# Windowed attention: value products per 64-query block in halves of TensorE's columns, one normalisation per 128 queries and 16 heads

## The diff under test

A value product now takes the 64 queries of one block as weights (par 0 or 1), and writes them to the lower or the upper 64 partitions of PSUM; it moves the 17 columns of that block's window alone. A unit has 48 matmuls instead of 24, which alternate between the two halves of the array's columns within each pass. All 16 heads of a tile share one PSUM bank, and the banks 6 and 7 alternate by tile instead of by half of the heads. VectorE normalises once per tile, with one reciprocal of 128x16 and one multiplication of 128x256, instead of twice with a reciprocal of 128x8 and two multiplications of 64x128. TensorE waits for the normalisation two tiles back, at the first unit of a tile.

```diff
--- before.py
+++ after.py
@@ -114,7 +114,7 @@
         rs2 = sb("rs2", [P, TP])
         mhalf = sb("mhalf", [P, TP])
         epst = sb("epst", [P, TP])
-        rden = sb("rden", [P, 2, HH])
+        rden = sb("rden", [P, 2, H])
         lg = sb("lg", [P, TP, E])
         lmx = sb("lmx", [P, TP])
         ls = sb("ls", [P, TP, E])
@@ -528,15 +528,17 @@
                 pe.wait_ge(s_pl[u % 2], TP * i + u // 2 + 1)
                 if u == 0:
                     pe.wait_ge(n_v2, 32 * (i + 1))
-                if u == 1:
+                if u == 2:
                     pe.wait_ge(s_ml, 2 * (i + 1))
-                if u >= 2:
-                    pe.wait_ge(s_a, 2 * TP * i + u - 1)
+                if u >= 4 and half == 0:
+                    pe.wait_ge(s_a, TP * i + c - 1)
                 for hh in range(HH):
+                    h = HH * half + hh
                     for n, (a, b) in enumerate(PASSES):
-                        mm = pe.matmul(ps[:, 6 + half, hh * 2 * V1:(hh + 1) * 2 * V1],
-                                       pr[:, u % 3, a, hh * P:(hh + 1) * P], vv[:, b, :, c, HH * half + hh, :],
-                                       start=n == 0, stop=n == 2)
+                        for par in range(2):
+                            mm = pe.matmul(ps[par * BLK:(par + 1) * BLK, 6 + c % 2, h * V1:(h + 1) * V1],
+                                           pr[:, u % 3, a, hh * P + par * BLK:hh * P + (par + 1) * BLK],
+                                           vv[:, b, par, c, h, :], start=n == 0, stop=n == 2)
                 mm.then_inc(s_av, 1)
 
             def output_projection(i):
@@ -605,7 +607,7 @@
                 if more:
                     for k in range(KC):
                         ctx_transposes(i + 1, k)
-                pe.wait_ge(s_a, 2 * TP * (i + 1))
+                pe.wait_ge(s_a, TP * (i + 1))
                 for k in range(KC):
                     transpose(2 + k, att, k, s_at)
                 if more:
@@ -986,20 +988,14 @@
                 low(vv[:, 1, 1, 2 * q:2 * q + 2, :, 0:DK], ps[:, 6 + q, :].rearrange("p (t h d) -> p t h d", t=2, h=H),
                     vv[:, 0, 1, 2 * q:2 * q + 2, :, 0:DK], s_vh, 2 * i + q + 1, s_vl)
 
-            def normalise_att(i, u):
-                c, half = divmod(u, 2)
-                o = ps[:, 6 + half, 0:HH * 2 * V1].rearrange("p (h r v) -> p h r v", h=HH, r=2)
-                dve.wait_ge(s_av, 2 * TP * i + u + 1)
-
-                dve.reciprocal(rden[:, half, :], o[:, :, 1, DK]).then_inc(s_rd, 1)
-                dve.wait_ge(s_rd, 2 * TP * i + u + 1)
-                for r in range(2):
-                    rows = slice(r * BLK, (r + 1) * BLK)
-                    a = dve.tensor_tensor(
-                        att[rows, c, half * P:(half + 1) * P].rearrange("p (h d) -> p h d", h=HH),
-                        o[rows, :, r, 0:DK],
-                        rden[rows, half, :].unsqueeze(2).to_broadcast([BLK, HH, DK]), ALU.mult)
-                a.then_inc(s_a, 1)
+            def normalise_att(i, c):
+                o = ps[:, 6 + c % 2, 0:H * V1].rearrange("p (h v) -> p h v", h=H)
+                dve.wait_ge(s_av, 2 * TP * i + 2 * c + 2)
+
+                dve.reciprocal(rden[:, c % 2, :], o[:, :, DK]).then_inc(s_rd, 1)
+                dve.wait_ge(s_rd, TP * i + c + 1)
+                dve.tensor_tensor(att[:, c, :].rearrange("p (h d) -> p h d", h=H), o[:, :, 0:DK],
+                                  rden[:, c % 2, :].unsqueeze(2).to_broadcast([P, H, DK]), ALU.mult).then_inc(s_a, 1)
 
             def max_low(i, half):
                 cols = slice(half * 2 * P, (half + 1) * 2 * P)
@@ -1040,13 +1036,13 @@
                 for u in range(2 * TP):
                     if u % 2:
                         probs_low(i, u)
-                    if u >= 1:
-                        normalise_att(i, u - 1)
+                    if u >= 2 and u % 2 == 0:
+                        normalise_att(i, u // 2 - 1)
                     if more and u == 0:
                         norm_statistics(i + 1)
                     if with_experts and u in (1, 2, 4, 5):
                         experts(i - 1, 2, (1, 2, 4, 5).index(u))
-                normalise_att(i, 2 * TP - 1)
+                normalise_att(i, TP - 1)
                 if more:
                     first_norm(i + 1)
                 for k in range(KC):
```

## The computation

```python
def _L0_xattn_ref(query, key, value, Wq, bq, Wk, bk, Wv, bv, Wo, bo):
    N_HEADS, D_K, WINDOW = 16, 16, 64
    q, k, v = proj(query, Wq, bq), proj(key, Wk, bk), proj(value, Wv, bv)   # (b, head, s, 16)
    scores = jnp.einsum('bhqd,bhkd->bhqk', q, k) / np.sqrt(D_K)
    keep = (jnp.abs(i - j) <= WINDOW) & (j <= i)
    scores = jnp.where(keep[None, None], scores, -jnp.inf)
    attn = jax.nn.softmax(scores, axis=-1)
    out = jnp.einsum('bhqk,bhkd->bhqd', attn, v)
    return out.transpose(0, 2, 1, 3).reshape(b, s, D_MODEL) @ Wo.T + bo
...
x = x + tanh(g_xattn[0]) * _L0_xattn_ref(_layernorm(x), ctx_1024, ctx_1024, ...)
x = x + tanh(g_ffn[0]) * _L0_ffn_ref(_layernorm(x), gate_w, gate_b, expert_w, expert_b)   # top 2 of 8 experts
```

## Baseline

| what | value |
|---|---|
| median of 3 runs | 516.59 us (516.12 to 516.78) |
| profiled execution | 518.67 us, its span 516.9 us |
| mean granted TensorE clock | 0.947 |
| TensorE matmuls busy | 438.5 us (85%), 6552 matmuls |
| VectorE busy | 402.4 us (78%), 920 instructions |
| ScalarE busy | 279.6 us (54%) |
| GpSimd busy | 267.7 us (52%) |
| value products L537: matmuls / weight loads | 49.8 / 45.2 us, 1536 each |
| normalising multiplications L998 | 36.9 us, 128 of 289 ns |
| chain that ended last, by line | L478 (experts) 23%, L1234 (low part on GpSimd) 8%, L537 5% |

### Profiler output for the unedited kernel

The page is one execution under the profiler, slowest core; times in us unless marked ns, Lnnn a source line. Parts: engine busy times, 40 slices in busy tenths (PEclk is TensorE's granted clock), DMA queues, the critical chain, the costliest instruction groups (busy, mean ns, idle before and its releaser), DMA issues.

```text
span 516.9 us, 16313 instructions
## 1 busy us (share of the span) xinstructions
PE 438.5 (85%) x6552; PEld 275.7 (53%) x6552; DVE 402.4 (78%) x920; ACT 279.6 (54%) x474; POOL 267.7 (52%) x230
## 2 busy tenths in 40 slices
PE   3557698898979897998979897998989898996697
PEld 2345675466635564566635564566536564564343
DVE  3858788779876988778886988788886998676645
ACT  4435834496427843496427752596428752593240
POOL 3011601487147934586147934496157934494274
PEclk9998779999989998999989998999989998997889
DMA  6582007310632008120632018110722027000001
GB/s 165 189 211 87 5 5 180 84 54 14 148 94 84 10 22 221 28 76 13 156 85 84 10 46 197 50 54 13 170 70 87 7 61 184 15 12 22 1 10 42
DMA packets 38141, 39.63 MB, mean 77 GB/s; under 512 B 4409, under 2 KB 34017, under 8 KB 38113
## 3 DMA queue, kind: packets, MB, share of 16 engines
q1 hardware_dynamic: 37264, 39.24, 28.1%
q10 hardware_dynamic: 848, 0.00, 0.1%
HBM read 11.69 MB, written 4.19 MB: 31 GB/s over the span
## 4 chain that ended last, share of the span: by engine, by line
PE 41%; DVE 16%; POOL 14%; DMA 9%; ACT 7%; SPq 6%; issue 6%; POOLq 0%; DVEq 0%; ACTq 0%
PE ps L478 23%; POOL pr L1234 8%; DMA q_op<-qs 8%; PE ps L537 5%; PE ps L497 4%; SPq L297 4%; PE ps L381 4%; POOL e_in L1217 3%; PE ps L521 3%; DVE st L908 2%; DVE res L1062 2%; SPq L282 2%; DVE mx L930 2%; DVE pr L864 2%; ACT cT L684 1%
## 5 line engine op out<-in xcount | busy, mean ns | idle before, releaser
L478 PE MATMUL ps<-eT,y2T 128*128 128x512 f16 x768 | 195.6, 396 | 1.8 <-DVE ls L942 0.8
L478 PEld LDWEIGHTS ps<-eT,y2T 128*128 128x128 f16 x768 | 69.9, 101 | 78.1 <-issue 13.9
L719 ACT ACTIVATE e_in<-ps,gs 128x256 f32<-128x256 f32 x184 | 75.2, 467 | 50.1 <-PE ps L478 49.8
L1234 POOL TENSOR_TENSOR pr<-pf,pr 128x1024 f16<-128x1024 f32 x32 | 69.5, 2172 | 35.6 <-ACT pf L754 35.6
L930 DVE TENSOR_REDUCE mx<-ps 128x4 f32<-128x384 f32 x128 | 63.2, 547 | 11.2 <-PE ps L497 11.0
L537 PE MATMUL ps<-vv,pr 128*128 128x34 f16 x1536 | 49.8, 180 | 24.3 <-POOL pr L1234 20.3
L751 ACT ACTIVATE pr<-ps 128x1024 f16<-128x1024 f32 x64 | 65.0, 1015 | 6.1 <-PE ps L521 6.1
L537 PEld LDWEIGHTS ps<-vv,pr 128*128 128x128 f16 x1536 | 45.2, 97 | 39.6 <-POOL pr L1234 30.1
L754 ACT ACTIVATE pf<-ps 128x1024 f32<-128x1024 f32 x64 | 65.0, 1015 | 2.1 <-POOL pr L1234 1.2
L864 DVE TENSOR_TENSOR pr<-pf,pr 128x1024 f16<-128x1024 f32 x32 | 50.7, 1585 | 12.9 <-ACT pf L754 12.7
L497 PE MATMUL ps<-k_op,q_op 128*32 128x96 f16 x2048 | 37.5, 219 | 18.6 <-DMA q_op<-qs 18.6
(11 more groups left out here) (127 smaller groups left out, 690.1 us busy)
## 6 DMA issues: line engine op xcount, KB each, us to landing
k_op<-ks SPq DMA_DIRECT2D x48, 256.0 KB
q_op<-qs SPq DMA_DIRECT2D x24, 256.0 KB
c_in<-in_ctx SPq DMA_DIRECT2D x8, 512.0 KB, 4.6
x_in<-in_x SPq DMA_DIRECT2D x8, 512.0 KB, 3.7
out<-acc SPq DMA_DIRECT2D x32, 128.0 KB, 1.7
vv<-vv SPq DMA_DIRECT2D x8, 272.0 KB, 3.3
e_in<-in_L_ffn_expert_w SPq DMA_DIRECT2D x1, 2048.0 KB, 14.1
vv<-vv SPq DMA_DIRECT2D x8, 204.0 KB, 3.4
```

Source lines behind the costliest of these rows:

```text
L478: mm = pe.matmul(ps[:, bank, :], y2T[:, a, k, t * P:(t + 1) * P], eT[:, w, k, e * 512:(e + 1) * 512], start=m == 0, stop=m == 5)
L719: a = act.activation(tmp[:, t % 3 % 2, e, q * D:(q + 1) * D], ps[:, expert_bank(j, t, e), q * D:(q + 1) * D], ACT.Copy, scale=gs[:, t, 2 * ...
L1234: pool.tensor_tensor(pr[:, u % 3, 1, :], pf[:, 0, :], pr[:, u % 3, 0, :], ALU.subtract).then_inc(s_pl[0], 1)
```

## A guess before measuring

GpSimd, working without a gap, was taken to bound the value stage, leaving only each batch's tail on the path. There -0.12 + 2 x 0.02 = -0.08 us per batch, -0.7 us over eight, gave 515.9 us (513.8 to 519.0).

## Timing with the edit

The edit cost 7.6% of the run time.

The changed kernel takes 555.86 us (554.55 to 556.05) against 516.40 us (516.12 to 516.78), each the median of four runs: a ratio of 1.076 (95% interval 1.074 to 1.078): 39.5 us slower. Its profiled execution took 555.98 us with a span of 554.2 us, and the mean granted clock of TensorE fell from 0.947 to 0.911.

The account below looks back on a forecast made before the run.

Parts of the forecast that it names:

- the sum: Per batch, VectorE's tail saving plus two blocks' weight-load change: -0.12 + 2 x 0.02 = -0.08 us; -0.7 us over eight.
- The size of a 64-column weight load: TensorE's value products: 13 to 16 ns per load, so 0.62 to 0.77 us per block against 0.67.
- a longer value product would vanish in TensorE's waits for GpSimd: Middle of the value stage: a somewhat longer value product costs nothing, as TensorE idles 1.64 us before the seventh block's.
- VectorE's tail: End of a batch: one reciprocal (0.22 us) and one multiplication (0.42 to 0.50) replace 0.80 us, saving 0.1 to 0.15.
- The slower way that the prediction named: 64-column loads keep 28 ns: tail grows 1.2 us per batch, near 526 us, 520 if half hidden; slower side's chance 0.25.

## Afterwards

### Why the prediction was wrong

The prediction was 515.9 us (513.8 to 519.0), nearly no change; the kernel takes 555.86 us.

**The main cause had no term in the sum.** The change doubles the value matmuls, which lengthens TensorE's loop body from 1676 to 2059 instructions. A body of 1676 is replayed without a fetch: from 140 to 420 us the kernel before has no transfer on the queue that has 44 in the changed kernel. The larger one is fetched anew in each pass, some ten transfers of instructions each, and TensorE stands still for 4.4 to 4.9 us behind each of the five jumps back, 23.1 us in all. With TensorE's loop written out and all of the change kept, the kernel took 523.02 us: 32.8 of the 39.5 us lost are the price of jumping in a body that does not stay resident. The same was done to the kernel before, and it kept its time (515.42 us). The kernel before showed a loss of this kind without anything of the change: with 96 instructions added to its loop, by cutting every other tile's experts' matmuls in two, it took 551.56 us (544.03 to 554.29), with 192 added 542.27 us. I counted the new matmuls by their duration alone and never by their number in the loop.

**The standstill costs more than its length.** The granted clock is 0.50 behind it, so the second experts' product runs at the lower level too (2.15 to 2.62 us behind the five jumps, against 1.47 to 1.84 in the kernel before). Without the loop the changed kernel's experts' matmuls were busy for 191.5 us, with it for 199.7; the ten products behind the five jumps make up 8.0 of these 8.2 us. TensorE's wait for the stacked queries (q_op) was 22.3 us with the loop and 16.9 without, for which no run gives a reason. 23.1 + 8.2 + 5.4 = 36.7 us stand against the 35.4 us between the two profiled executions from which they are read (555.98 and 520.60 us).

**The size of a 64-column weight load was too small.** I had put it at 13 to 16 ns, between loads of 32 columns (12 ns) and of 128 (28 ns). It is 17.5 ns (0.84 us for 48), so a unit's weight loads take 0.84 us instead of 0.67, and its matmuls 0.93 instead of 0.77. The straight line through the two loads that I had gives 17.3 ns at 64 columns, so the estimate lay below what its own rows said. The Trainium skill, page "TensorE: Matmul & The Clock Gate", section on fast weight load, states that the fast form needs weights of all 128 columns and not fp32. By that, halving the columns would leave the fast form and save less than half of the time. The trace has 17.5 ns, more than half of 28, but with all three widths on one line it shows no loss of a fast form.

**That a longer value product would vanish in TensorE's waits for GpSimd held only in part.** With TensorE's loop written out in both, the changed kernel is 7.6 us slower than the kernel before (523.02 and 515.42 us). Their profiled executions differ by 7.4 us: 2.1 until the first batch's attention transposes, 0.8 in the second batch, 3.6 over the next six, 0.9 behind. In a full batch the eight units are 1.3 us longer together (8 x 0.16), and 3.6 us over six batches is 0.6 each, so about half of it did vanish; it is unevenly spread, from -0.5 to 2.0 us per batch. In the first batch TensorE was granted 0.76 of full clock on average (50 to 66 us) with 24 matmuls per unit, and 0.50 with 48; a unit took 1.46 us there instead of 0.77 to 0.87, and TensorE was busy for 15.38 of these 16 us instead of 10.45:

```profile
50.00:66.00 16.00, 10.45 (x279) 9.94 (x280) 12.24 (x30) 11.83 (x13) 9.54 (x6) 0.76 0.01 4
50.00:66.00 16.00, 15.38 (x444) 14.64 (x446) 6.60 (x10) 11.16 (x12) 8.52 (x6) 0.50 0.02 5
```

Without the loop, undoing the merged normalisation and keeping the half-column products left the time at 523.51 us. So the half-column products are the likelier owner of the remainder; that run's experts' matmuls had a lower clock (197.0 us busy instead of 191.5), which leaves a share of a few us for the merged normalisation open.

**VectorE's tail was right.** One reciprocal and one multiplication take 0.26 + 0.42 = 0.68 us instead of 0.80 at the end of a batch, 0.12 saved as forecast, and VectorE is busy for 24.0 us less. No run shows any of this in the time.

**The slower way that the prediction named had the right sign and the wrong mechanism.** It had a load of 64 columns at the full 28 ns, and 520 to 526 us; that load took 17.5 ns, and most of the loss came from the loop. That the changed kernel without the loop lies in this interval (523.02 us) is luck.

### What to carry to other kernels

Before you trade few matmuls for many inside a hardware loop, count the instructions of the loop body on that engine, and look at the page for "q8 instruction" transfers and for an idle time on "issue" behind the jump: no fetches inside the loop means that the body is resident, and that there is a step above it. In this kernel the step lay above 1676 instructions of TensorE and was reached at 1772, and it cost 25 to 35 us over five jumps; writing the loop out took it away, though the instructions were still fetched. A saving on an engine off the path (24 us of VectorE here) did not pay for 0.16 us more per unit on TensorE. And when a price lies between two measured ones, try the straight line through them first: it gave 17.3 ns, and 17.5 was measured.

### What the runs showed of the hardware

- The height of the step is no measure of the excess: 96, 192 and 576 instructions above 1676 gave 551.56, 542.27 and 546.96 us.
- Near the step one execution can have both kinds of pass: the body of 1772 instructions was fetched anew in four passes (nine transfers each, standstills of 5.20 to 5.81 us) and passed once more without a transfer or a standstill.
- The page of the Trainium skill, "Runtime: NRT & Kernel Launch", section "Instruction fetch mechanics", gives 2048 instructions for TensorE's memory; a body of 1772 was already fetched anew in most passes. The measurement decides. A body of 1676 instructions was passed about five times without one fetch on the queue.
- Written out, the same code of the changed kernel has 63 fetches and no standstill.
- In the changed kernel a low part on GpSimd that began while VectorE's was running took longer, by somewhat less than the time for which the two overlapped: 3.11 us with 1.13 us of overlap (the rows below), 2.68 us with 0.69, and 2.13 us in every case with no more than 0.02. In the kernel before GpSimd's began first in all full batches, and it stayed at 2.13 us with up to 0.68 us of overlap; in its last batch it began second twice, and took 2.76 and 2.88 us. Both operations read two SBUF operands.

```profile
244.54 2.33 DVE L866 TENSOR_TENSOR pr<-pf,pr 128x1024 f16<-128x1024 f32 x1
...
245.74 3.11 POOL L1230 TENSOR_TENSOR pr<-pf,pr 128x1024 f16<-128x1024 f32 x1
```

  Without the loop, taking most of that away left the time where it was (523.51 against 523.02 us), with the reserve on the clock made above.
